# Row loads, diagonal tiles and routing weights moved in an attention and mixture-of-experts kernel

### What is the reference?

```python
# x: (8, 256, 256); 2048 rows of 256
xn = layernorm(x)
# attention branch
h = layernorm(xn) * ln_w + ln_b
Q, K, V = split(h @ W_in + b_in)            # rotary on half of Q and K
A = sum over rows of (K / |K|) * V          # one vector a batch
s = (A * Q) @ W_out + b_out + xn
# expert branch, E = 8, top 2
p = softmax(xn @ gate_weight.T); top_v, top_i = top_k(p, 2); top_v /= top_v.sum()
f = sum over experts of w_e * ((silu(xn @ gate_e) * (xn @ up_e)) @ down_e)
out = x + s * silu(f)
```

### Which lines change?

SyncE waits for the scatters and loads the rows of jobs 0 and 1 ahead of expert 1's down weights, where all row loads stood behind them. Pool makes the 32 diagonal tiles in two halves, behind its splits of experts 5 and 6, where it made them all after expert 7's. The routing weights are worked out by Pool behind expert 1, with e^m2 and the reciprocal as powers, where ScalarE made the exponential and VectorE the rest in the attention loop.

```diff
+DIAGONALS_AFTER = {5: range(0, NT // 2), 6: range(NT // 2, NT)}
@@ SyncE
             sp.wait_ge(s_first_lo, FIRST_GU)
             sp.dma_start(st_gu[:, :, :], w_gu[:, 1, :, :]).then_inc(s_stgu1, 16)
+            sp.wait_ge(s_scat, 16 * TOPK * NT)
+            for j in range(2):
+                load(j, j % 2)
             sp.wait_ge(s_first_lo, FIRST_PARTS)
             sp.dma_start(st_dn, w_dn[:, 1, :, :]).then_inc(s_stdn1, 16)
-
-            sp.wait_ge(s_scat, 16 * TOPK * NT)
-            for j in range(4):
+            for j in range(2, 4):
                 load(j, j % 2)
@@ Pool
+            pool.memset(base_e[:, :], math.e)
+            pool.memset(minus1[:, :], -1.0).then_inc(s_base, 1)
+            pool.wait_ge(s_base, 1)
...
+            def diagonals(tiles):
+
+                pool.wait_ge(s_wts, 2)
+                for t in tiles:
+                    for c in range(TOPK):
+                        ins = pool.tensor_scalar(diag[:, t, c, :], ident, wts[:, c, t:t + 1], None, ALU.mult)
+                ins.then_inc(s_diag, 1)
+
+            def weights():
+
+
+                m2, larger, ahead, more, ex = (rt[:, n, :] for n in (2, 4, 5, 6, 7))
+                pool.wait_ge(s_ahead, 1)
+                link(pool.tensor_tensor(ex, base_e[:, 0:1].broadcast_to([P, NT]), m2, ALU.pow))
+                link(pool.tensor_scalar(larger, ex, 1.0, None, ALU.add))
+                link(pool.tensor_tensor(larger, larger, minus1[:, 0:1].broadcast_to([P, NT]), ALU.pow))
+                link(pool.tensor_tensor(ex, ex, larger, ALU.mult))
+
+                link(pool.tensor_tensor(more, larger, ex, ALU.subtract))
+                link(pool.tensor_tensor(more, more, ahead, ALU.mult))
+                pool.tensor_tensor(wts[:, 0, :], ex, more, ALU.add).then_inc(s_wts, 1)
+                pool.tensor_tensor(wts[:, 1, :], larger, more, ALU.subtract).then_inc(s_wts, 1)
...
                 if e in ADD_AFTER:
                     add_input(ADD_AFTER[e])
+                if e == 1:
+                    weights()
+                if e in DIAGONALS_AFTER:
+                    diagonals(DIAGONALS_AFTER[e])
...
-            pool.wait_ge(s_wts, 1)
-            for t in range(NT):
-                for c in range(TOPK):
-                    ins = pool.tensor_scalar(diag[:, t, c, :], ident, wts[:, c, t:t + 1], None, ALU.mult)
-            ins.then_inc(s_diag, 1)
@@ ScalarE
-            act.wait_ge(s_second, 1)
-            act.activation(ex[:, :], rt[:, 2, :], ACT.Exp).then_inc(s_exp, 1)
-
-            act.activation(unused[:, :], ones[:, 0:1], ACT.Sqrt)
-
...
-            act.wait_ge(s_diag, 1)
+            act.wait_ge(s_ready, E)
             for k in range(NT // 2):
                 gates(k)
@@ TensorE
-            pe.wait_ge(s_diag, 1)
+            pe.wait_ge(s_diag, len(DIAGONALS_AFTER))
@@ VectorE: weights_of_ranks, weights_ahead and weights leave the attention loop
                 if b == 0:
                     jobs()
-                if b == 1:
-                    weights_of_ranks()
-                if b == 2:
-                    weights_ahead()
-                if b == 3:
-                    weights()
+                    dve.tensor_tensor(ahead, i1, i2, ALU.is_gt).then_inc(s_ahead, 1)
```

More of the change, by code:

```diff
@@ L2 @@
+import math
 from contextlib import ExitStack
@@ L121, in moe_mix_kernel @@
         cum = sb("cum", [P, ET])
-        ex = sb("ex", [P, NT])
+        base_e = sb("base_e", [P, 1])
+        minus1 = sb("minus1", [P, 1])
         slot = sb("slot", [P, ET])
@@ L225, in moe_mix_kernel @@
         s_logit = sem("s_logit"); s_lT = sem("s_lT"); s_rows = sem("s_rows"); s_pick = sem("s_pick"); s_pos = sem("s_pos")
-        s_second = sem("s_second"); s_exp = sem("s_exp"); s_slots = sem("s_slots"); s_jobs = sem("s_jobs"); s_wts = sem("s_wts")
+        s_base = sem("s_base"); s_ahead = sem("s_ahead"); s_slots = sem("s_slots"); s_jobs = sem("s_jobs"); s_wts = sem("s_wts")
         s_qkv = sem("s_qkv"); s_rot = sem("s_rot"); s_right = sem("s_right"); s_rope = sem("s_rope"); s_kn = sem("s_kn")
@@ L977, in _ @@
             te = lambda a: a.rearrange("p (e t) -> p t e", e=E)
-            top, i1, m2, i2, larger, ahead, more = (rt[:, n, :] for n in range(7))
+            top, i1, m2, i2 = (rt[:, n, :] for n in range(4))
+            ahead = rt[:, 5, :]
             rev = cst[:, C_REV:C_REV + ET]
@@ L991, in _ @@
             link(dve.scalar_tensor_tensor(slot[:, :], first[:, :], -3e38, gap[:, :], ALU.mult, ALU.add))
-            dve.tensor_reduce(m2, te(slot[:, :]), AX_X, ALU.max).then_inc(s_second, 1)
-            dve.wait_ge(s_second, 1)
+            link(dve.tensor_reduce(m2, te(slot[:, :]), AX_X, ALU.max))
             link(dve.tensor_tensor(et(tmp[:, :]), et(slot[:, :]), bc(m2, NT), ALU.is_equal))
@@ L1068, in _ @@
             weigh(0, 0)
[L1070 to L1086, removed]
             def first_low(n):
```

### What did one profiled run look like?

The page is one execution under the profiler, slowest core; times in us unless marked ns, Lnnn a source line. Parts: engine busy times, 40 slices in busy tenths (PEclk is TensorE's granted clock), DMA queues, the critical chain, the costliest instruction groups (busy, mean ns, idle before and its releaser), DMA issues.

```text
span 328.2 us, 6606 instructions
## 1 busy us (share of the span) xinstructions
PE 301.1 (92%) x1800; PEld 257.9 (79%) x1801; DVE 147.7 (45%) x351; ACT 130.8 (40%) x308; POOL 217.5 (66%) x193
## 2 busy tenths in 40 slices
PE   8797969999948999999999999999999999997864
PEld 8464859889937789888988988988988988986531
DVE  2777967877741333333233243243343333320435
ACT  3765235666524243343334334334334324331211
POOL 2970057777239902994999978809809999777770
PEclk9999999999985999999999999999999999999965
DMA  6999012322522521271271562551552222345474
GB/s 197 367 384 340 9 64 96 110 101 98 176 69 75 196 64 48 58 245 48 60 243 48 176 174 71 178 184 56 182 177 64 71 89 64 111 125 133 130 219 130
DMA packets 27662, 44.57 MB, mean 136 GB/s; under 512 B 3329, under 2 KB 22657, under 8 KB 26626
## 3 DMA queue, kind: packets, MB, share of 16 engines
q1 hardware_dynamic: 22274, 24.49, 22.7%
q0 software_dynamic: 5376, 19.93, 19.4%
HBM read 27.89 MB, written 16.52 MB: 135 GB/s over the span
## 4 chain that ended last, share of the span: by engine, by line
PE 68%; POOL 9%; DVE 9%; issue 6%; ACT 3%; DMA 3%; POOLq 1%; SPq 0%; ACTq 0%
PE bank L798 30%; PE bank L818 14%; PE bank L729 7%; POOL hT L434 4%; PE bank L807 4%; PE bank L760 3%; POOL hT L440 3%; PE bank L769 2%; PE bank L742 2%; POOL xn L427 2%; PE bank L890 2%; DMA hT<-rows,slots_i 1%; PE bank L748 1%; DMA xs<-in_x 1%; DVE bns L904 1%
## 5 line engine op out<-in xcount | busy, mean ns | idle before, releaser
L798 PE MATMUL bank<-gu_h,parts_j 128*128 x312 | 102.6, 411 | 0.0
L798 PEld LDWEIGHTS bank<-gu_h,parts_j 128*128 128x128 f32 x312 | 56.6, 192 | 11.0
L798 PE MATMUL bank<-gu_l,parts_j 128*128 x156 | 62.2, 399 | 0.0
L818 PE MATMUL bank<-dn_h,parts_j 128*128 x312 | 57.3, 280 | 1.6 <-DVE parts_j L1137 1.6
L368 POOL TENSOR_TENSOR gu_h<-st_gu,ones 128x2048 fp32r<-128x2048 f32 x7 | 25.2, 3596 | 50.4 <-PE bank L818 39.5
L1137 DVE TENSOR_TENSOR parts_j<-bank,parts_j 128x512 fp32r<-128x512 f32 x39 | 27.0, 691 | 69.7 <-ACT parts_j L600 69.7
L818 PEld LDWEIGHTS bank<-dn_h,parts_j 128*128 128x128 f32 x312 | 50.7, 188 | 5.3 <-issue 1.8
L357 POOL DMA_INDIRECT rows<-xn,slots_i x32 | 32.1, 1003 | 30.2 <-DVE slots_i L1065 20.8
L1132 DVE TENSOR_TENSOR work_j<-bank,work_j 128x512 f32<-128x512 f32 x39 | 27.0, 691 | 54.1 <-PE bank L798 54.1
L605 ACT ACTIVATE work_j<-bank 128x256 f32<-128x256 f32 x39 | 14.9, 383 | 87.3 <-PE bank L818 87.3
L818 PE MATMUL bank<-dn_l,parts_j 128*128 x156 | 44.2, 283 | 0.0
(11 more groups left out here) (150 smaller groups left out, 490.8 us busy)
## 6 DMA issues: line engine op xcount, KB each, us to landing
st_gu<-in_w_gu POOLq DMA_DIRECT2D x6, 1024.0 KB, 5.2
rows<-parts_j SPq DMA_DIRECT2D x1, 4992.0 KB, 22.0
work_j<-rows SPq DMA_DIRECT2D x39, 128.0 KB, 2.1
rows<-work_j SPq DMA_DIRECT2D x39, 128.0 KB, 1.7
work_j<-in_w_dn POOLq DMA_DIRECT2D x6, 512.0 KB, 4.4
st_gu<-in_w_gu SPq DMA_DIRECT2D x2, 1024.0 KB, 14.7
work_a<-in_x POOLq DMA_DIRECT2D x4, 512.0 KB, 5.0
result<-xs SPq DMA_DIRECT2D x8, 256.0 KB, 2.5
```

The lines of the kernel that those rows point to most:

```text
L798: ins = pe.matmul(bank[2 * up + u][:, :], a[:, u, k, :], c, start=(n == 0), stop=(n == 3 * KD - 1))
L818: ins = pe.matmul(bank[6][:, 0:D], a[:, u, c, :], b_, start=(n == 0), stop=(n == 3 * KI - 1))
```

### How fast was the old version?

| | |
|---|---|
| median of 3 runs | 331.14 us |
| profiled execution, its own time | 331.03 us |
| its span, first to last instruction | 328.2 us |
| granted TensorE clock, mean | 0.963 |
| PE busy | 301.1 us (92%) |
| Pool busy | 217.5 us (66%) |
| VectorE busy | 147.7 us (45%) |
| ScalarE busy | 130.8 us (40%) |
| chain that ended last, by engine | PE 68%, Pool 9%, DVE 9%, issue 6%, ACT 3%, DMA 3% |

### What was predicted before the run?

TensorE was taken to bound the kernel through the 39 expert jobs, with waits at the experts' entry and the end. Terms 7.4 + 5.8 + 0.5 = 13.7 us gave 317.4 us, range 314 to 322.

### Did it help?

Change in run time: -3.6%.

The changed kernel takes 319.0 us (median of 4 runs, 318.44 to 320.31) against 331.16 us before (median of 4, 329.2 to 331.59): a ratio of 0.9641, 95% interval 0.9593 to 0.9688, 12.2 us faster. The forecast was 317.4 us, 13.7 us faster. The profiled execution took 318.72 us, with a span of 316.9 us, where the kernel before took 331.03 us with a span of 328.2. So the spans differ by 11.3 us and the times by 12.3; the last 1.0 us lies outside the span (2.8 us before, 1.8 after), a remainder that went from 1.8 to 2.6 us in other executions of the kernel before.

What follows compares the result with a forecast made beforehand.

Steps and rivals of the forecast that it cites:

- 7.4 us for the entry: Entry to the experts: 5.8 us of PE idle time removed plus 1.6 us from a faster clock.
- 5.8 us for the end: End of the kernel: gathers start at 273.4 us instead of 279.2 and pull the end in by 5.8 us.
- 0.5 us for the routing weights: Routing weights: leaving VectorE in three batches, and ScalarE losing the exponential with its table loads, gives about 0.5 us.
- The load of the first rows stood in the queue behind expert 1's down weights: Entry to the experts: row load issued at about 87 us instead of 95.80, landed when PE arrives at 93.7.
- The first gate and up pair would fall from 4.38 to 2.81 us: First expert products on PE: idle time causes the slow clock, so removing it saves 1.57 us.
- about a microsecond of slowed turns and products against a short new wait: Entry, mix and turns: about a microsecond of slowing set against a short new wait for the last batch's key norms.
- a store that landed at 273.1 for expert 6's last: Before the gathers: expert 6's last store landed at 273.1 us, so gathers could start at 273.4.
- The fear that expert 7's stores would hold up the second sixteen gathers: End: expert 7's last real store must land within 20 us of expert 6's; five real jobs give back about 4 us.
- The diagonals fit behind experts 5 and 6: Pool between expert splits: two portions of 9.3 us fit, as idle time before expert 7's split is 9.20 us.
- every later split on Pool waiting for PE: Job loop: every later Pool split waits for PE, so no other bound is close behind.
- The prediction's way to a slower kernel: Powers on Pool behind expert 1 take some 25 us or more, delaying expert 2's weights: about 335 us, chance 0.02.

### Why was the prediction right, and which of its terms were off?

The kernel became 12.2 us faster (331.16 to 319.0 us), and 13.7 was forecast. The main cause is two waits on the critical path, one at each end of the 39 expert jobs, which the change takes away: the entry to the experts became 5.5 us shorter (13.34 to 7.80) and the end 7.0 us shorter (29.6 to 22.6), while the jobs themselves took 191.6 us in both traces. The forecast was a sum of three terms: 7.4 us for the entry, 5.8 us for the end and 0.5 us for the routing weights. Both main causes were named rightly. That the sum came so near is in part luck: the entry gave 1.9 us less than its term, the end 1.2 us more, and the weights nothing that can be measured. Each part was undone alone: with the row loads put back the kernel took 325.6 us and its entry 13.46; with the diagonal tiles put back behind expert 7 it took 326.89 us and its end 29.9.

**The load of the first rows stood in the queue behind expert 1's down weights, so that PE idled 5.84 us: right, but not the whole of what held it.** The rows are now loaded at 88.50 and PE turns them the moment it gets there. Two things held them, as a kernel with the loads ahead of the weights but still behind the wait for expert 0's last low part (the last piece of its split weights, for which SyncE waits ahead of the down weights) shows: it took 322.77 us and its entry 11.41, so by the entries of the traces (7.80, 11.41 and 13.46 with the loads put back) the wait in program order costs 3.6 us and the weights ahead in the queue 2.1. The Trainium skill (DMA: Bandwidth & Descriptors, Queues, rings and completion order) says that each DMA engine consumes the descriptors of a ring in ring order; the 2.1 us agree with it.

**The first gate and up pair would fall from 4.38 to 2.81 us, as the clock would no longer drop: this step failed.** It took 4.55 us. The prediction put the slow clock down to the 5.84 us of idle time alone. With that gone, PE still did little between 94.9 and 98.1 us: idle for 0.94 and 0.57 us, and between them a product of one-column matmuls (eight records of the trace) and four turns. The granted clock fell to 0.50, the lower level of 1.2 GHz, in the changed kernel and in three other kernels that left these stretches as they were, where the pair took 4.52 to 4.60 us. These are the stretches 97 to 100 us of the changed kernel (us, busy time of PE, PEld, DVE, ACT, POOL, then the granted clock, DMA share, GB/s):

```profile
97.00:98.00 1.00, 0.56 (x5) 0.33 (x4) 0.00 (x0) 0.63 (x4) 1.00 (x1) 1.00 0.63 74
98.00:99.00 1.00, 0.87 (x2) 0.78 (x3) 0.17 (x1) 1.00 (x3) 1.00 (x1) 0.53 0.82 291
99.00:100.00 1.00, 1.00 (x4) 0.71 (x3) 0.70 (x2) 0.28 (x1) 1.00 (x1) 0.50 0.77 291
```

With matmuls on ones put into both idle stretches the clock stayed at 2.4 GHz and the pair took 2.79 us, in one trace; that kernel's time, 319.43 us, was not better. The rest of the entry came out as forecast: the prediction set about a microsecond of slowed turns and products against a short new wait, and the new waits (0.94 + 0.57 = 1.5 us) and the faster turn and products (3.12 us before, 1.73 after, 1.4 us less) do cancel. So the entry's term was 5.5 us, not 7.4: 1.7 of the missing 1.9 us are this step (4.55 against 2.81).

**The gathers at the end, which waited for the diagonal tiles, would start 5.8 us sooner and pull the end in by as much: right in kind, and mis-sized twice, in opposite ways.** The prediction took a store that landed at 273.1 for expert 6's last, as the chain named it. It was that of the next job: the store behind which the changed kernel's gathers start was issued at 262.12, 32.2 us ahead of the end of the last down product, and the store in that place before was issued at 266.44, one job ahead of the one that landed at 273.1. Measured from the end of the last down product (298.59 before, 294.30 after), the gathers started 19.2 us ahead of it before and 29.6 us ahead of it after, 10.3 us sooner. Of this the end got only 7.0 us, as the chain now ends over PE's sums and VectorE's finish, 1.33 us for each of eight pieces. A kernel with 20 of the 32 tiles behind expert 7, whose gathers start 2.9 us later than the changed kernel's, took 318.98 us against 319.0: that much is slack. The fear that expert 7's stores would hold up the second sixteen gathers did not come true; in the trace they follow the first without a wait.

**The diagonals fit behind experts 5 and 6: right.** They took 9.31 and 9.30 us, the idle time ahead of expert 7's split was 9.20, and the jobs cost the same 191.6 us. The prediction also had every later split on Pool waiting for PE. One doesn't: expert 4's starts without idle time in both traces (at 173.77 before, 169.46 after), which cost nothing here.

**The weights' move gives about 0.5 us: too much.** With the routing weights back on ScalarE and VectorE the kernel took 319.6 us (319.25 to 319.76) against 319.0 (318.44 to 320.31), no difference that these runs can tell. Between the two traces whose attention loop had the full clock throughout, one with the weights on VectorE and one with them on Pool, the loop differs by 0.15 us (48.27 and 48.12). The powers took 2.93 and 2.92 us for 16 columns, and the whole of the weights 7.7 us of Pool (116.85 to 124.5), and expert 2's split still waited for PE another 0.59 us. The prediction's way to a slower kernel, powers of 25 us in all, was far off.

**The attention loop, not in the sum,** took 1.4 us more in the changed kernel's trace, because the granted clock was low from about 47 to 50 us, behind 2.7 us of idle PE (42.5 to 45.2) that both kernels have. In the trace of the kernel before it stayed full. Six of the eight traces have such a stretch; it begins between 44.4 and 47.7 us and makes the loop about 1.4 us longer in three of them and 2.6 to 3.2 us in the other three, one of which is the kernel with the routing weights put back. The Trainium skill (TensorE: Matmul & The Clock Gate, Part 1: The HAM clock gate) says that the window over which the gate looks is free-running, so that the same kernel shows different numbers of slow matmuls at its start from run to run. The eight traces are of eight kernels with the same PE work there, and their different beginnings agree with it, but no kernel here has two traces.

The two traces without the stretch are those of the kernels that load the first rows behind the weights. But the load itself comes some 40 us after the stretch, and the untraced executions of the kernel with the row loads put back took 2.0 to 3.4 us more than the traced one, as if they had it. All four executions of the changed kernel have a mean granted clock (0.979 to 0.984) near that of the trace with the stretch (0.983), while 12 of 14 executions of the kernel before have 0.960 or more, and its trace without the stretch has 0.963. That points to the stretch being rarer before; but the clock at the entry and at the end is in these means too, so whether the change made it likelier, at a price of 1.4 us or more, stays open. It also makes the medians of single parts uncertain by 1 to 3 us: the two undone parts cost 6.6 and 7.9 us by medians, together 14.5, where the whole change gained 12.2; the stages of the traces give 5.5 to 5.7 us for the entry and 7.0 to 7.3 us for the end.

### What carries over to other kernels?

A transfer that PE waits for is issued as soon as its own input is complete, ahead of anything in the same queue that is needed later, and ahead of waits that belong to that other transfer. Work that an engine does just ahead of the closing stage may fit into its earlier waits, so look for room there. What the end gains is bounded by the next chain (here PE's sums and VectorE's finish), so read that from the rows as well. When a wait is removed, do not count on a faster clock as well before you have looked at what the engine does in the stretch that is left: here the clock was low behind two short idle stretches with little work between them, and stayed full in the one trace in which they were filled.

### What did the runs show of the hardware?

- PE's granted clock fell to half at the entry although its longest idle stretch there was 0.94 us (first pair 4.55 us); with both idle stretches filled with matmuls it stayed full (2.79 us, one trace).
- A power on Pool over 128x16 fp32 took 2.93 us, where a multiplication of the same size took 0.22 us.
- At an idle stretch of 2.7 us on PE (about 42.5 to 45.2 us) the clock fell to half in six of the eight traces, between 0.6 us ahead of its end and 2.3 us behind it, and not in two, with the same PE work around it. It made the attention loop 1.4 to 3.2 us longer.
- Pool issued the gathers of 128 rows one every 1.25 us (0.95 us and 0.30 us between).
